# Graph attention: three of eight heads transposed in 32x32 blocks on VectorE and regrouped by DMA, in place of TensorE

**Profiler page.** The page is one execution under the profiler, slowest core; times in us unless marked ns, Lnnn a source line. Parts: engine busy times, 40 slices in busy tenths (PEclk is TensorE's granted clock), DMA queues, the critical chain, the costliest instruction groups (busy, mean ns, idle before and its releaser), DMA issues.

```text
span 1293.8 us, 26904 instructions
## 1 busy us (share of the span) xinstructions
PE 1258.2 (97%) x10368; PEld 881.2 (68%) x10368; DVE 1033.0 (80%) x1876; ACT 1056.8 (82%) x1844; POOL 433.1 (33%) x359
## 2 busy tenths in 40 slices
PE   5899999999999999999999999999999999999996
PEld 5667677666767667667676776767677676666663
DVE  4788888888787888878888788888878888788883
ACT  3788888888888888888888888888888888888983
POOL 1223123443233442243442234432334422334424
PEclk9799999999999999999999999999999999999999
DMA  8833384334742367423663327543366333742210
GB/s 269 235 105 116 112 200 155 115 106 146 209 144 82 123 165 201 132 96 110 183 193 123 107 94 203 163 133 118 101 178 188 115 107 117 194 123 81 83 34 25
DMA packets 119741, 177.39 MB, mean 137 GB/s; under 512 B 10560, under 2 KB 82752, under 8 KB 119616
## 3 DMA queue, kind: packets, MB, share of 16 engines
q1 hardware_dynamic: 119616, 175.68, 46.1%
HBM read 126.36 MB, written 49.28 MB: 136 GB/s over the span
## 4 chain that ended last, share of the span: by engine, by line
PE 94%; DVE 2%; DMA 1%; ACT 1%; SPq 1%; POOL 0%; issue 0%; POOLq 0%; ACTq 0%; DVEq 0%
PE ring L495 37%; PE attn L515 22%; PE score L459 18%; PE ring L402 7%; PE ring L534 5%; PE ring L413 3%; PE ring L525 2%; DVE proj_out L724 1%; ACT proj_out L622 1%; PE proj L402 1%; DMA k_stack<-k_parts 1%; DMA k_parts<-k_out 0%; DMA x_raw<-xT 0%; SPq L252 0%; DVE neg_logits L752 0%
## 5 line engine op out<-in xcount | busy, mean ns | idle before, releaser
L495 PE MATMUL ring<-ident,neg_logits 128*128 128x128 f32 x4096 | 627.0, 277 | 5.8 <-DVE proj_out L724 4.6
L752 DVE CUSTOM_DVE_ANT_0 neg_logits<-score,log_adj 128x1024 f32<-128x1024 f32 x512 | 620.6, 1214 | 10.0 <-PE score L459 8.9
L639 ACT ACTIVATE neg_logits<-neg_logits,neg_max 128x1024 f32<-128x1024 f32 x512 | 591.8, 1156 | 36.4 <-DVE neg_max L752 28.4
L495 PEld LDWEIGHTS ring<-ident,neg_logits 128*128 128x128 f32 x4096 | 483.7, 141 | 202.2 <-issue 70.8
L690 ACT COPY probs_T<-ring 128x512 f32<-128x512 f32 x608 | 344.7, 585 | 116.3 <-PE ring L495 108.6
L807 DVE COPY probs_T<-ring 128x512 f32<-128x512 f32 x416 | 287.3, 691 | 160.5 <-PE ring L495 152.2
L459 PE MATMUL score<-k_stack,q_stack 128*128 128x512 f32 x1024 | 366.4, 439 | 10.1 <-DMA q_stack<-q_parts 8.3
L515 PE MATMUL attn<-probs_T,v_sb 128*32 128x256 f32 x4096 | 312.9, 389 | 0.7 <-ACT probs_T L690 0.7
L853 POOL TENSOR_SCALAR adj_in<-adj_in 128x1024 f32<-128x1024 f32 x64 | 177.2, 2783 | 42.3 <-DMA adj_in<-adj 42.3
L892 POOL TENSOR_TENSOR x_bo<-x_bo,bo_row 128x512 f32<-128x512 f32 x32 | 41.0, 1280 | 411.7 <-DMA x_bo<-x 411.7
L459 PEld LDWEIGHTS score<-k_stack,q_stack 128*128 128x128 f32 x1024 | 155.7, 192 | 13.2 <-issue 8.9
(11 more groups left out here) (56 smaller groups left out, 757.7 us busy)
## 6 DMA issues: line engine op xcount, KB each, us to landing
adj_in<-adj SPq DMA_DIRECT2D x64, 512.0 KB, 4.5
k_stack<-k_parts SPq DMA_DIRECT2D x128, 256.0 KB, 5.1
q_stack<-q_parts SPq DMA_DIRECT2D x256, 128.0 KB, 2.9
k_parts<-proj_out SPq DMA_DIRECT2D x28, 512.0 KB, 2.7
q_parts<-proj_out SPq DMA_DIRECT2D x28, 512.0 KB, 2.7
x_raw<-xT SPq DMA_DIRECT2D x16, 512.0 KB, 4.2
x_bo<-x SPq DMA_DIRECT2D x32, 256.0 KB, 2.9
out<-normed SPq DMA_DIRECT2D x32, 256.0 KB, 2.9
```

The lines of the kernel that those rows point to most:

```text
L495: mm = nc.tensor.transpose(bank[:, k * P:(k + 1) * P], neg_logits[j % LSLOTS][:, kt * P:(kt + 1) * P], ident[:])
L639: nc.scalar.activation(neg_logits[j % LSLOTS][:], neg_logits[j % LSLOTS][:], ACT.Exp, bias=neg_max[j % LSLOTS][:], scale=-1.0, accum_out=r ...
L752: nc.vector.tensor_tensor_reduce(neg_logits[j % LSLOTS][:], score[j % 2][:], log_adj[t][:], -1.0, NEVER, ALU.add, ALU.min, neg_max[j % LSL ...
```

**Timings so far.**

| what | us |
|---|---|
| time, median of 3 runs (1295.53 to 1296.1) | 1295.81 |
| profiled execution, its own time | 1295.61 |
| span of the profile | 1293.8 |
| TensorE matmul busy | 1258.2 (97%) |
| VectorE busy | 1033.0 (80%) |
| ScalarE busy | 1056.8 (82%) |
| GpSimd busy | 433.1 (33%) |
| DMA queue q1, share of 16 engines | 46.1% |

**Reference program.**

```python
B, N, D, H = 8, 1024, 256, 8          # DK = D // H = 32, all float32
q = (x @ Wq.T + bq).reshape(b, n, H, DK).transpose(0, 2, 1, 3)   # k and v alike
logits = jnp.einsum('bhqd,bhkd->bhqk', q, k) / np.sqrt(DK)
logits = logits + jnp.log(jnp.clip(adj, 1e-8, None))[:, None, :, :]
attn = jax.nn.softmax(logits, axis=-1)
out = jnp.einsum('bhqk,bhkd->bhqd', attn, v)
out = out.transpose(0, 2, 1, 3).reshape(b, n, d) @ Wo.T + bo
return _layer_norm(x + out, gamma, beta)
```

**Patch.** Units are now ordered four heads per tile (head = 4 * (j // 8) + j % 4, tile = j % 8 // 4). The units of heads 0, 2 and 4 (six of sixteen a pair: j = 0, 4, 2, 6, 8, 12) are not transposed by TensorE. VectorE transposes them in 32x32 blocks into one of three `turned_probs` slots, and SyncE moves the blocks across partitions with 16 transfers a unit, each 32 partitions of 1 KB, into `probs_T`. The product with the values reads these heads with a strided pattern, and waits for the transfers; its steps are gathered at four points of a pair. ScalarE copies all halves of the ring that are left, VectorE none. The split x has one buffer in the loop in place of two; ring order, waits and the place of some loads follow from the new order.

```diff
-PV_STEPS = {1: (0,), 2: (1,), 3: (2,), 4: (3, 4), 5: (5,), 6: (6,), 7: (7,)}
+TURNED_HEADS = (0, 2, 4)
+TURNED_SLOTS = 3
+PV_STEPS = {1: (0, 1, 2, 3), 4: (4, 5, 6, 7), 10: (0, 1, 2, 3), 14: (4, 5, 6, 7)}
...
-LOG_STEPS = (11, 14)
+LOG_STEPS = (10, 14)
...
-SCALAR_TAKES_A = (0, 7, 9)
+VECTOR_TAKES_A = ()
...
-    return 2 * (j // 4) + j % 2, (j % 4) // 2
+    return QH * (j // HALF) + j % QH, j % HALF // QH
+
+def turned(j):
+
+    return unit(j)[0] in TURNED_HEADS
...
+        def in_place(n):
+
+            return 16 * GROUPS * GROUPS * ((n - 1) // TURNED_SLOTS + 1)
...
+            def regroup(g, j):
+
+                if not turned(j):
+                    return
+                head, t = unit(j)
+                n = turned_units(g, j)
+                if g > 0:
+
+                    sp.wait_ge(pv_done, QUADS * (g - 1) + j // HALF + 1)
+                sp.wait_ge(turned_ready, n)
+                placed = probs_T[j // HALF][:, head % QH].rearrange("p k q -> p (k q)").rearrange(
+                    "p (i t n) -> p i t n", i=GROUPS, t=QT)
+                for i in range(GROUPS):
+                    for gr in range(GROUPS):
+                        sp.dma_start(placed[gr * DK:(gr + 1) * DK, i, t, :],
+                                     turned_probs[(n - 1) % TURNED_SLOTS][i * DK:(i + 1) * DK, gr]
+                                     .rearrange("p k r -> p (k r)")).then_inc(regrouped[(n - 1) % TURNED_SLOTS], 16)
...
+                regroup(g, 0)
+                regroup(g, 2)
                 if last_of_batch and has_next:
...
+                regroup(g, 4)
                 if has_next:
 
                     sp.wait_ge(scores_ready, UNITS * g + HALF)
                     load_q(0, g + 1)
...
+                regroup(g, 6)
...
+                regroup(g, 8)
                 if projecting:
                     store_projection(g, b, i, 1)
+                regroup(g, 10)
...
+                regroup(g, 12)
...
+                regroup(g, 14)
...
@@ values, on TensorE
                 if kt == 0:
+                    for j in range(HALF * quad, HALF * quad + HALF):
+                        if turned(j):
+                            n = turned_units(g, j)
+                            pe.wait_ge(regrouped[(n - 1) % TURNED_SLOTS], in_place(n))
...
+                    if quad * QH + hh in TURNED_HEADS:
+
+                        probs = probs_T[quad][:, hh].rearrange("p k q -> p (k q)").rearrange(
+                            "p (i t k r) -> p k t i r", i=GROUPS, t=QT, k=KT)[:, kt]
+                    else:
+                        probs = probs_T[quad][:, hh, kt, :]
...
+                    if has_cur and not turned(j):
+
                         pe.wait_ge(probs_ready, UNITS * g + j + 1)
...
+            def turn(g, j):
+
+                n = turned_units(g, j)
+                dve.wait_ge(probs_ready, UNITS * g + j + 1)
+                if n > TURNED_SLOTS:
+
+                    dve.wait_ge(regrouped[(n - 1) % TURNED_SLOTS], in_place(n - TURNED_SLOTS))
+                nc.vector.transpose(turned_probs[(n - 1) % TURNED_SLOTS][:].rearrange("p g k r -> p k g r"),
+                                    neg_logits[j % LSLOTS][:].rearrange("p (k g r) -> p k g r", k=KT, g=GROUPS)
+                                    ).then_inc(turned_ready, 1)
```

More of the change, by code:

```diff
@@ L57 @@
 assert OUTS_PAIR * PPB == OUTS * HALVES
-RING = 3
[L63 to L74, removed]
-SCALAR_TAKES_A = (0, 7, 9)
@@ L79, in unit @@
-def unit(j):
-    return 2 * (j // 4) + j % 2, (j % 4) // 2
[L85 to L100, removed]
+STATS_STEPS = (12, 13)
+VECTOR_TAKES_A = ()
+def unit(j):
+    return QH * (j // HALF) + j % QH, j % HALF // QH
@@ new lines, in turned, with bank_uses @@
+def turned(j):
+    return unit(j)[0] in TURNED_HEADS
+RING = 3
+def bank_uses(g):
+    has_prev, has_cur, projecting = g > 0, g < PAIRS, g < PAIRS - PPB
+    order = []
+    for j in range(UNITS):
+        if has_cur and not turned(j):
+            order.append(("a", j))
+        if j == INV_STEP and has_prev:
+            order.append(("inv", 1))
+        if j == HALF + INV_STEP and has_cur:
+            order.append(("inv", 0))
+        if j - OUT_STEP in range(QT) and has_prev:
+            order.append(("out", j - OUT_STEP))
+        if j in PROJ_STEPS and projecting:
+            order.append(("proj", PROJ_STEPS.index(j)))
+        if has_cur and not turned(j):
+            order.append(("b", j))
+    return order
@@ new lines, in evacuator, with evacuated @@
+def evacuator(item):
+    return "vector" if item[0] == "a" and item[1] in VECTOR_TAKES_A else "scalar"
+RING_ORDER = [(g, item) for g in range(PAIRS + 1) for item in bank_uses(g)]
+PLACE = {entry: n for n, entry in enumerate(RING_ORDER)}
+EVACS = {"vector": [0], "scalar": [0]}
+for _g, _item in RING_ORDER:
+    for _engine, _counts in EVACS.items():
+        _counts.append(_counts[-1] + (_item[0] in "ab" and evacuator(_item) == _engine))
+def evacuated(g, item, engine):
+    return EVACS[engine][PLACE[g, item] + 1]
@@ L103, in graph_attention, with bank_of @@
+def bank_of(g, item):
+    return PLACE[g, item] % RING
 def graph_attention(nc, x, xT, adj, wqT, wkT, wvT, woT, bq, bk, bv, bo, gamma, beta, out):
@@ L137, in graph_attention @@
         x_raw = sb("x_raw", [P, DC, TOK])
-        x_hi = [sb(f"x_hi{h}", [P, DC, TOK], F32R) for h in range(HALVES)]
-        x_lo = [sb(f"x_lo{h}", [P, DC, TOK], F32R) for h in range(HALVES)]
+        x_hi = sb("x_hi", [P, DC, TOK], F32R)
+        x_lo = sb("x_lo", [P, DC, TOK], F32R)
+        turned_probs = [sb(f"turned_probs{s}", [P, GROUPS, KT, DK]) for s in range(TURNED_SLOTS)]
         proj_out = [sb(f"proj_out{s}", [P, 2, TOK], F32R) for s in range(2)]
@@ L161, in graph_attention @@
             x_raw1 = sb("x_raw1", [P, DC, TOK], F32, early)
+            x_hi1 = sb("x_hi1", [P, DC, TOK], F32R, early)
+            x_lo1 = sb("x_lo1", [P, DC, TOK], F32R, early)
             k_out = [sb(f"k_out{h}", [P, DC, 2, TOK], F32R, early) for h in range(HALVES)]
@@ L202, in graph_attention @@
         scalar_evac = sem("scalar_evac")
+        turned_ready = sem("turned_ready")
+        regrouped = [sem(f"regrouped{s}") for s in range(TURNED_SLOTS)]
         inv_ready = sem("inv_ready")
@@ L222, in over_pairs, with straight_units, turned_units @@
             body(PAIRS, B, 0, True, False, False, False)
+        def in_place(n):
+            return 16 * GROUPS * GROUPS * ((n - 1) // TURNED_SLOTS + 1)
+        def straight_units(g, j):
+            return (UNITS - QT * len(TURNED_HEADS)) * g + sum(not turned(x) for x in range(j + 1))
+        def turned_units(g, j):
+            return QT * len(TURNED_HEADS) * g + sum(turned(x) for x in range(j + 1))
         block = ctx.enter_context(nc.Block())
@@ L337, in attend @@
                     load_v(0, b)
+                regroup(g, 0)
+                regroup(g, 2)
                 if last_of_batch and has_next:
                     wait_stored(b, (5, 4))
-                    sp.wait_ge(scores_ready, UNITS * g + 4)
+                    sp.wait_ge(scores_ready, UNITS * g + 6)
                     load_k(0, b + 1)
+                regroup(g, 4)
                 if has_next:
@@ L349, in attend @@
                         load_k(1, b + 1)
-                if not (isinstance(g, int) and g < 2):
+                if g >= 2:
                     store_out(g - 2)
+                regroup(g, 6)
                 if projecting:
@@ L357, in attend @@
                     load_v(1, b)
-                if last_of_batch and has_next:
-                    sp.wait_ge(scores_ready, UNITS * g + 12)
-                    load_k(2, b + 1)
+                regroup(g, 8)
                 if projecting:
                     store_projection(g, b, i, 1)
+                regroup(g, 10)
                 if has_prev:
@@ L367, in attend @@
                              .rearrange("(s p) d -> p s d", p=P)).then_inc(x_loaded, 16)
+                if last_of_batch and has_next:
+                    sp.wait_ge(scores_ready, UNITS * g + 14)
+                    load_k(2, b + 1)
+                regroup(g, 12)
                 if has_next:
@@ L373, in attend @@
                         load_k(3, b + 1)
[L374 to L378, removed]
+                more_adj = projecting or i < PPB - 2
+                if more_adj:
+                    sp.wait_ge(log_adj_ready, QT * g + QT + 1)
+                    load_adj(0, g + 2)
+                regroup(g, 14)
+                if more_adj:
+                    sp.wait_ge(log_adj_ready, QT * g + QT + 2)
+                    load_adj(1, g + 2)
                 if projecting:
@@ L394, in _, with channel_projection, value_projection @@
         def _(pe):
-            def channel_projection(bank, h, o):
+            def channel_projection(bank, hi, lo, o):
                 w, m = o // 2, o % DC
                 terms = [(wp, xp, c) for c in range(DC)
-                         for wp, xp in ((w_hi, x_hi), (w_hi, x_lo), (w_lo, x_hi))]
```

(107 more changed lines are left out.)

5 lines of the change are left out of this document (removed).

**Effect.** Slower: a run takes 88.8% more time than it did.

The changed kernel took 2445.75 us (2444.3 to 2446.46, 4 runs) beside 1295.67 us before: ratio 1.8875, 95% interval 1.8843 to 1.8908. The span of its profile is 2444.7 us.

What follows compares the result with a forecast made beforehand. SyncE was taken as the bound: 43 us a pair for 96 new issues plus 8 us for those already there, 51 us over 32 pairs, 1640 us; predicted 1630 us, range 1440 to 1760.

Steps and rivals of the forecast that it cites:

- SyncE becomes the bound, and TensorE's gain turns into a wait of the product with the values: On SyncE and TensorE: SyncE bounds at 51 us a pair, and the product with the values waits for the regrouped heads.
- An issue costs 0.45 us whatever its size: SyncE's issues: cost hardly depends on size, 0.45 us each with the gap, read from the k and q loads.
- The term of 96 issues: SyncE's new transfers for the turned units: 96 a pair, 3072 in all, put at 43 us a pair.
- A pair comes to about 51 us, some 1630 us in all: SyncE's time per pair of query tiles: 43 us of new issues plus 8 us of existing ones, over 32 pairs.
- the others: SyncE's issues already there: 12 a pair of q and k and about six others, adding 8 us a pair.
- 1 us a pair: SyncE's pauses: it works in order and seldom runs dry, so 1 us a pair was allowed.
- cheaper issues: Some SyncE issues stand at 0.37 us; this was set against the allowance for SyncE running dry.
- The transpose on VectorE costs about 1.2 us: VectorE's 192 block transposes of 128x1024: 1.21 us from its other pass over that shape, an estimate of 230 us.
- The other engines alone would allow 1150 to 1200 us: TensorE, VectorE and ScalarE without SyncE: about 1150 to 1200 us, ScalarE and TensorE both near 34 us a pair.
- the 180 us that were counted on from TensorE's transposes: TensorE's probability transposes: 1536 of 4096 go, taking 180 us off the chain of waits.

**Why the direction was right and the time much too low.**

The main cause of the slowdown is that the change gives SyncE 3072 more DMA issues, and each issue of a transfer from SBUF to SBUF takes 0.65 us of its program: 1995 of 2445 us. Four facts show it. With half the bytes in each transfer and the same count, the kernel took 2438.17 us. With a quarter of the issues and all the bytes, the blocks staying in their group of partitions, it took 1371.12 us. With a quarter of the issues handed to ScalarE it took 2034.8 us. And the chain of waits after the change is 87% SyncE, 94% TensorE before.

- *SyncE becomes the bound, and TensorE's gain turns into a wait of the product with the values.* Right. That product waits 752 us for the regrouped blocks; SyncE pauses for 103 us of the 2445.
- *An issue costs 0.45 us whatever its size.* This is the step that failed. Size indeed has hardly any weight (16 KB and 32 KB take 0.63 us, 128 KB 0.64), but the loads that the price was taken from go from device memory to SBUF. The new transfers go from SBUF to SBUF: 16 of them take 10.04 us, and 7.38 us when only their source is moved to device memory. The term of 96 issues was put at 43 us a pair and is 61 us in an ordinary one, 62 us in the mean. The kernel with only the source moved to device memory took 1960.17 us, so the dearer kind of issue is worth 486 us.
- *A pair comes to about 51 us, some 1630 us in all.* It was 76 us a pair. Of the 813 us that were missed, 619 are the 3072 new issues (1995 us against 1376), 91 the others (347 us against 256; there are 644, 20 a pair and not 18), and 103 are pauses, for which 1 us a pair had been allowed and then set off against cheaper issues. Even at the cheap price it was 1960 us: SyncE's trace with the source in device memory gives 1509 us for the 3072 issues (a mean of 0.49 us, as some take far longer than 0.46), 319 us for the others and 131 us of pauses. Of these pauses 52 us are seven waits at the change of batch, in which SyncE has issued the store of the projected values and waits for it to land before it loads them; such a wait was 7.4 us there, 6.4 us after the change and 2.6 us before it. The start and the end of the program are another 37 us or so.
- *The transpose on VectorE costs about 1.2 us.* Right: 1.24 us. The Trainium skill ("VectorE: DVE Perf Modes", The three transpose paths) says that VectorE transposes 32x32 blocks only and no whole 128x128 block; that is why this kernel has to move blocks between groups of partitions afterwards. It does so with sixteen transfers a unit; whether fewer would do wasn't tried. The Trainium skill ("DMA: Bandwidth & Descriptors", Anatomy of one DMA) also gives a fixed cost of about 2.0 us for a transfer on GpSimd's path; these transfers are issued by SyncE, and their median was 1.8 us from issue to landing. But latency was not the price, the issue was.
- *The other engines alone would allow 1150 to 1200 us.* Wrong, though it didn't set the time. With one transfer of 32 KB a unit from the second pair on, the kernel took 1325.08 us beside 1293.3 us before, and some 30 us of that are its first two pairs; from the third on a pair took 38.7 us beside 38.8 us. So the 180 us that were counted on from TensorE's transposes are not earned even when the issues are all but gone: the chain passes between TensorE, VectorE and ScalarE (33%, 22% and 11%), and no engine is over 82% busy. Issuing the block transpose behind the logits brought 21 us (1303.85 us). The bytes have a price too, which the prediction put at nothing: with four transfers a unit and all the bytes a pair took 41.4 us, 2.6 us more, three further issues a unit included. How much of the lost gain is the product in four lumps, the order of the heads or the single copying engine wasn't tried and stays open.

The range of 1440 to 1760 us rested on one price. A price for the right kind of transfer could not be read from the kernel before, which had no transfer from SBUF to SBUF.

**What to carry to other kernels.**

Count the DMA issues of a change per iteration, multiply by the time of one issue on the engine that makes them, and compare with the iteration, before looking at bytes: here the 61 us of 96 issues outlasted the 40 us of the old iteration, with the DMA engines 39% busy. Fewer and larger transfers are the first thing to look for: with four a unit in place of sixteen the kernel was 1075 us faster, though no run here shows a form with four that also puts the blocks in place. Take the price from a transfer of the same kind (same source and target memory), and if there is none, say that the price is unknown and widen the range. Taking work off the engine that leads the chain is worth its time only if the others keep their slack in the new order; a run with the new cost all but taken out shows this at once.

**What the runs showed of the hardware.**

- An issue from SyncE in a run of back-to-back issues took 0.63 us from start to start for SBUF to SBUF, 0.46 us for device memory to SBUF with the same 32 rows of 1 KB. For SBUF to SBUF it was 0.63 us with 32 rows of 512 B and 0.64 us with 32 x 4 rows of 1 KB.
- The issue behind one from SBUF to SBUF is dearer too: the store of a projection took 0.58 us behind SBUF to SBUF issues, 0.42 us behind those from device memory, and 0.38 us by itself before the change.
- ScalarE and SyncE issue side by side, at a median of 614 and 591 ns; SyncE's alone had the same median of 591 ns.
- TensorE's granted clock was lower in the kernels in which it waited more: mean 0.991 before (97% busy), 0.927 with four issues a unit (80%), 0.738 after the change (52%).
